# Two spectral layers on eight cores: the third stage reordered, its inverse transform on quarters of the TensorE array, padded products and an early bound in the second stage

**Profile.** One profiled execution on the slowest core, in us unless ns is written; L12 is line 12 of the kernel. 1 busy time (PEld: TensorE's weight loads), 2 busy tenths in 40 slices (PEclk: granted clock), 3 DMA queues, 4 the chain that ended last, 5 costly groups with the idle time before them and its releaser, 6 DMA issues. The chain is left out here.

```text
span 813.6 us, 17124 instructions; the slowest of 8 cores (785.4 to 813.6 us)
## 1 busy us (share of the span) xinstructions
PE 760.6 (93%) x6813; PEld 664.1 (82%) x6813; DVE 548.3 (67%) x1333; ACT 433.6 (53%) x905; POOL 148.5 (18%) x150
## 2 busy tenths in 40 slices
PE   4989989999999999789969988999999999999997
PEld 4889989999999999766645567987798779877964
DVE  3978878788878888956445758357735773577344
ACT  4867597667575816081002458267626762676243
POOL 2305050505050515652013500000000000000000
PEclk9999999999999999955557999999999999999999
DMA  8997356455473100087001347027612761263025
GB/s 256 330 312 211 137 144 194 128 185 174 139 201 112 53 2 1 2 249 159 1 0 24 88 133 233 2 84 266 212 61 91 259 222 51 97 254 145 12 108 203
DMA packets 36062, 112.63 MB, mean 138 GB/s; under 512 B 3216, under 2 KB 13200, under 8 KB 35856
## 3 DMA queue, kind: packets, MB, share of 16 engines
q1 hardware_dynamic: 35120, 109.92, 42.4%
q10 hardware_dynamic: 864, 1.62, 0.7%
HBM read 83.02 MB, written 25.17 MB: 133 GB/s over the span
## 5 line engine op out<-in xcount | busy, mean ns | idle before, releaser
L392 PE MATMUL ps<-fwd_scale,xring 128*128 128x128 f32 x1344 | 155.2, 278 | 3.5 <-DVE high_low L526 3.5
L392 PEld LDWEIGHTS ps<-fwd_scale,xring 128*128 128x128 f32 x1344 | 153.0, 194 | 4.0 <-issue 4.0
L312 ACT ACTIVATE high_low<-ps 128x504 f16<-128x504 f32 x192 | 108.7, 590 | 79.6 <-PE ps L460 44.7
L526 DVE SCALAR_TENSOR_TENSOR high_low<-high_low,ps 128x504 f16<-128x504 f16 x192 | 128.0, 669 | 0.0
L1183 DVE SCALAR_TENSOR_TENSOR high_low<-ps,small,high_low 64x504 f16<-64x504 f32 (+1 forms) x128 | 93.9, 740 | 49.5 <-ACT high_low L1093 35.2
L676 PEld LDWEIGHTS ps<-fwd_sb,xin 128*128 128x128 f32 x768 | 97.2, 194 | 33.2 <-issue 32.8
L363 POOL TENSOR_SCALAR region<-high_low 128x504 f16<-128x504 f16 x64 | 92.1, 1468 | 131.8 <-ACT high_low L312 131.8
L1142 PEld LDWEIGHTS ps<-region,high_low 128*128 128x128 f16 x1280 | 107.0, 99 | 5.2 <-DVE high_low L1183 3.3
L452 PE MATMUL ps<-high_low 128*128 128x192 f16 x512 | 107.5, 248 | 3.9 <-DVE high_low L526 2.9
L1142 PE MATMUL ps<-region,high_low 128*128 128x192 f16 x1280 | 107.8, 248 | 3.1 <-DVE high_low L1183 3.1
L454 PE MATMUL ps<-high_low 128*128 128x192 f16 x512 | 107.4, 248 | 0.0
(11 more groups left out here) (214 smaller groups left out, 1048.0 us busy)
## 6 DMA issues: line engine op xcount, KB each, us to landing
xring<-x_gram SPq DMA_DIRECT2D x96, 512.0 KB, 6.4
xin<-x_patch SPq DMA_DIRECT2D x32, 768.0 KB, 5.9
out<-staged SPq DMA_DIRECT2D x48, 512.0 KB, 3.0
high_low<-filter_rows SPq DMA_DIRECT2D x1, 3840.0 KB, 26.1
region<-WBp SPq DMA_DIRECT2D x12, 192.0 KB, 3.5
high_low<-filter_rows SPq DMA_DIRECT2D x2, 960.0 KB, 23.3
wts<-weights ACTq DMA_DIRECT2D x1, 1024.0 KB, 10.7
region<-WBp SPq DMA_DIRECT2D x4, 240.0 KB, 4.1
```

Of the source, the lines that this page charges most:

```text
L312: act.activation(high[:, 1:, first:first + CHB], psD[b % 4].rearrange("p (q a s) -> p s (q a)", a=2, s=SLOTS)[:, 1:, :], ACT.Copy, scale=1 ...
L392: mm = pe.matmul(psD[b % 4][:, P * q:P * (q + 1)], xring[:, i % XRING, 4 * (b % 2) + q, :], fwd_scale[:, t % 2, :] if t else fwd_chunk[:, ...
L526: dve.scalar_tensor_tensor(out=low[:, 1:, cols], in0=high[:, 1:, cols], scalar=-1.0 if b < B_BANKS else -2.0, in1=v[:, 1:, :], op0=ALU.mul ...
```

**Timings so far.**

| | us |
|---|---|
| three runs | 811.44, 811.63, 884.26; median 811.63 |
| the profiled execution, time | 815.38 |
| its span (core 3, the slowest) | 813.6 |
| spans of cores 0 to 7 | 786.5, 788.7, 785.4, 813.6, 808.6, 785.7, 807.2, 809.8 |
| mean granted clock of cores 0 to 7 | 0.971, 0.965, 0.971, 0.935, 0.940, 0.971, 0.940, 0.939 |
| busy: PE (matmul), DVE (VectorE), ACT (ScalarE), POOL | 760.6 (93%), 548.3 (67%), 433.6 (53%), 148.5 (18%) |
| PE busy on inverse matmuls (L1164, 192 instructions) | 98.9 |
| DVE on splitting pieces (L1183, 128) | 93.9 |

**Computes.**

```python
def conv(x, w_proj, fft_filter):              # P = 8, DIM = 192
    y = jnp.einsum('oc,bchw->bohw', w_proj, x)
    yp = y.reshape(b, c, H // P, P, W // P, P).transpose(0, 1, 2, 4, 3, 5)
    yp = jnp.fft.irfft2(jnp.fft.rfft2(yp) * fft_filter, s=(P, P))
    return yp.transpose(0, 1, 2, 4, 3, 5).reshape(b, c, H, W)
# gn: group norm, 32 groups of 6 channels; x is (4, 192, 256, 256), float32
x = x + conv(gn(x), L0_w_proj, L0_fft_filter)
x = x + conv(gn(x), L1_w_proj, L1_fft_filter)
```

**Patch.** In the third stage:

- The basis `inv_sb` is laid out by halves. One `invert` now handles two turns: four matmuls of 64 rows by 64 columns, each on another quarter of the array, 512 float32 columns each, in place of two matmuls on the whole array. `mixed` and the output layout are split by channel half to suit.
- ScalarE copies the even turns and finishes half of each inverse; VectorE copies the odd turns and finishes the other half. Before, ScalarE copied every turn and VectorE finished every inverse.
- `psM` shares banks with the pieces' `psF`, no longer with `psT` and `psO`. The last inverse of a tile runs after the second mixing unit of the next. The lag of turns behind pieces is 2, from 3; a part's pieces come in the order (2, 0, 1); the turn ring has 4 places, from 3.
- A store is four DMA issues of 64 partitions, from one.

In the second stage the 64-column halves of `quadB` become two full-width products with zero-padded weights, and the bound on the matrices is mostly worked out inside the quad loop, by the smallest group variance.

```diff
-        inv_sb = sb("inv_sb", [P, P])
+        inv_sb = sb("inv_sb", [P, SLOTS])
...
                     for i in range(2):
-                        pe.matmul(dst[CB * i:CB * i + CB, :], wpt[:, 0, CA:CH], a_row(2 * g + i), start=True, stop=False)
-                    pe.matmul(dst[:, CA:CH], wqb[:], CBk[:, g, CA:CH], start=False, stop=True).then_inc(quad_ready, 1)
+                        pe.matmul(dst, wqb[:, i, :], a_row(2 * g + i), start=(i == 0), stop=False)
+                    pe.matmul(dst[:, CA:CH], wqb[:, 2, :], CBk[:, g, CA:CH], start=False, stop=True).then_inc(quad_ready, 1)
+                    if g == 1:
+                        pe.wait_ge(max_made, 1)
+                        pe.transpose(ps_max, maxes[:], ident_sb[:, 0:P]).then_inc(max_turned, 1)
+                    if g == 5:
+                        pe.wait_ge(max_diag, 1)
+                        pe.matmul(ps_maxbc, ones[0:8, :], diag8[:], start=True, stop=True).then_inc(max_ready, 1)
...
-                dve.wait_ge(max_turned, 1)
-                link(dve, dve.tensor_reduce(max8[:], ps_max, AX.X, ALU.max))
-                dve.tensor_scalar(diag8[:], ident_sb[0:8, 0:8], max8[:], None, ALU.mult).then_inc(max_diag, 1)
-                make_rhs(2)
-                dve.wait_ge(max_ready, 1)
...
+                dve.wait_ge(lowest_root, 1)
+                link(dve, dve.reciprocal(lowest[:, 2:3], lowest[:, 1:2]))
+                link(dve, dve.scalar_tensor_tensor(out=top, in0=w1g1, scalar=lowest[:, 2:3], in1=w0g0, op0=ALU.mult, op1=ALU.add))
...
                 dve.tensor_scalar(wscale[:], R0INV, bound[:, 8:9], None, ALU.mult).then_inc(bound_made, 1)
+                make_rhs(2)
...
-        psM = [ps[:, i, 0:UNIT * CH] for i in range(4)]
+        psM = [ps[:, 4 + i, 0:UNIT * CH] for i in range(4)]
         psT, psO = ps[:, 0:2, :], ps[:, 2:4, :]
...
+        def stage(t):
+            if t == 0:
+                for p in range(PIECES):
+                    yield "piece", p
+                return
+            for p in range(LAG if t < OWN else 0):
+                yield "piece", p
+            for q in range(QUADS):
+                yield "turn", (t - 1) * QUADS + q
+                if q + LAG < PIECES and t < OWN:
+                    yield "piece", q + LAG
+                if q and q % 2 == 0:
+                    yield "invert", (t - 1) * PAIRS_Q + q // 2 - 1
+            if t == OWN:
+                yield "invert", t * PAIRS_Q - 1
+        def mixing(t):
+            for i in range(UNITS):
+                yield "unit", i
+                if t and i == LATE_INVERSE:
+                    yield "invert", t * PAIRS_Q - 1
...
-                def invert(m):
-                    pe.wait_ge(t_taken, m + 1)
-                    if m >= 2:
-                        pe.wait_ge(o_done, m - 1)
-                    pe.matmul(psO[:, m % 2, :], inv_sb[:], tring[:, m % TRING, :], start=True, stop=True).then_inc(inv_ready, 1)
+                def invert(n):
+                    pe.wait_ge(t_even_taken, n + 1)
+                    pe.wait_ge(t_odd_taken, n + 1)
+                    if n:
+                        pe.wait_ge(o_even, n)
+                        pe.wait_ge(o_odd, n)
+                    for h in range(2):
+                        for a in range(2):
+                            rows, cols = slice(SLOTS * a, SLOTS * (a + 1)), slice(SLOTS * h, SLOTS * (h + 1))
+                            mm = pe.matmul(psO[cols, a, :], inv_sb[rows], tring[rows, (2 * n + h) % TRING, :], start=True, stop=True)
+                    mm.then_inc(inv_ready, 1)
+                def piece(t, p):
+                    if t and p < 4:
+                        pe.wait_ge((mix_even, mix_odd)[p % 2], UNITS // 2 * t - 1 + p // 2)
+                    forward(pe, t, p)
```

More of the change, by code:

```diff
@@ L74 @@
 TWINS = ((0, 4), (4, 8), (8, 12), (12, GROUPS_K))
+TWIN_COPIES = 4
 PARTS = 8
@@ L82 @@
 XSCALE = 8.0
-LAG = 3
+LAG = 2
+LATE_INVERSE = 1
 XIN = 3
 STAGED = 5
-TRING = 3
+TRING = 4
 def slots_of(k):
@@ L167, in build @@
         quad_ready, quad_taken = sem("quad_ready"), sem("quad_taken")
-        max_made, max_turned, max_diag, max_ready, bound_made = (
-            sem(n) for n in ("max_made", "max_turned", "max_diag", "max_ready", "bound_made"))
+        max_made, max_turned, max_diag, max_ready, bound_made, lowest_made, lowest_root = (
+            sem(n) for n in ("max_made", "max_turned", "max_diag", "max_ready", "bound_made", "lowest_made", "lowest_root"))
+        groups_ready = sem("groups_ready")
         means_spread, bias_ready, diag_made = sem("means_spread"), sem("bias_ready"), sem("diag_made")
@@ L178, in build @@
         mix_ready, mix_even, mix_odd = sem("mix_ready"), sem("mix_even"), sem("mix_odd")
-        t_ready, t_taken, inv_ready, o_done = sem("t_ready"), sem("t_taken"), sem("inv_ready"), sem("o_done")
+        t_even_ready, t_odd_ready, t_even_taken, t_odd_taken = (
+            sem(n) for n in ("t_even_ready", "t_odd_ready", "t_even_taken", "t_odd_taken"))
+        inv_ready, o_even, o_odd = sem("inv_ready"), sem("o_even"), sem("o_odd")
         o_out = [sem(f"o_out{i}") for i in range(STAGED)]
@@ L666, in build, with piece_of @@
         EARLY_PIECES = 4
+        def piece_of(p):
+            return p // 3, (2, 0, 1)[p % 3]
         def forward(pe, t, p):
-            n, (u, h) = t * PIECES + p, divmod(p, 3)
+            n, (u, h) = t * PIECES + p, piece_of(p)
             part = t * PARTS + u
@@ L841, in _ @@
                 group_mean(pe, ps_gv1, VAR).then_inc(var1_grouped, 1)
+                for cols, first, dst in ((0, 0, ps_groups[:, 0:22]), (2, 4, ps_groups[:, 22:GROUPS])):
+                    for r in range(2):
+                        mm = pe.matmul(dst, VAR[:, r:r + 1].to_broadcast([P, P]), gm[:, cols + r, first:P:CPG][:, 0:dst.shape[-1]],
+                                       start=(r == 0), stop=(r == 1))
+                mm.then_inc(groups_ready, 1)
                 pe.wait_ge(fold_made, GROUPS_K)
@@ L909, in _ @@
                     rows = cols = slice(CB * i, CB * i + CB)
-                    ins = dve.tensor_scalar(wqb[rows, cols], w0t[rows, 1, CA:CH], R0[rows, 1:2], None, ALU.mult)
+                    dve.tensor_scalar(wqb[:, i, cols], w0t[:, 0, CA:CH], R0[:, 0:1], None, ALU.mult)
+                    ins = dve.tensor_scalar(wqb[rows, 2, cols], w0t[rows, 1, CA:CH], R0[rows, 1:2], None, ALU.mult)
                 ins.then_inc(wpt_made, 1)
@@ L925, in product @@
                     return dve.tensor_tensor_reduce(out, now, fold, factor, 0.0, ALU.mult, ALU.add, accum_out=total)
+                w0g0, w1g1, inv_r0, top = (bound[:, j:j + 1] for j in (0, 2, 5, 6))
                 for g in range(GROUPS_K):
@@ L942, in _ @@
                             acc[:, 1, g:g + 1]).then_inc(quad_taken, 1)
+                    if g == 2:
+                        dve.wait_ge(max_turned, 1)
+                        link(dve, dve.tensor_reduce(max8[:], ps_max, AX.X, ALU.max))
+                        dve.tensor_scalar(diag8[:], ident_sb[0:8, 0:8], max8[:], None, ALU.mult).then_inc(max_diag, 1)
+                    if g == 8:
+                        dve.wait_ge(max_ready, 1)
+                        link(dve, dve.tensor_copy(bound[:, 0:8], ps_maxbc))
+                        dve.tensor_tensor(w0g0, w0g0, bound[:, 1:2], ALU.mult)
+                        link(dve, dve.tensor_scalar(w1g1, w1g1, bound[:, 3:4], 1.0 / MAT_BOUND, ALU.mult, ALU.mult))
+                        link(dve, dve.scalar_tensor_tensor(out=top, in0=w0g0, scalar=float(CH), in1=inv_r0, op0=ALU.mult, op1=ALU.add))
+                        dve.tensor_tensor(w1g1, w1g1, top, ALU.mult)
+                        link(dve, dve.tensor_scalar(w0g0, w0g0, inv_r0, 1.0 / MAT_BOUND, ALU.add, ALU.mult))
                     if g == 3:
@@ L965, in _ @@
                 dve.wait_ge(var1_grouped, 1)
-                reciprocal_root(R1, root1_done, var1_eps, ps_gv1)
+                link(dve, dve.tensor_scalar(VE, ps_gv1, EPS, None, ALU.add))
+                dve.sem_inc(var1_eps, 1)
+                dve.wait_ge(groups_ready, 1)
+                link(dve, dve.tensor_reduce(lowest[:, 0:1], ps_groups, AX.X, ALU.min))
+                dve.tensor_scalar(lowest[:, 0:1], lowest[:, 0:1], EPS, TINY, ALU.add, ALU.max).then_inc(lowest_made, 1)
+                refine_root(R1, root1_done)
                 def make_rhs(g):
@@ L1031, in build @@
         centB = sb("centB", [P, HALF])
-        psM = [ps[:, i, 0:UNIT * CH] for i in range(4)]
+        psM = [ps[:, 4 + i, 0:UNIT * CH] for i in range(4)]
         psT, psO = ps[:, 0:2, :], ps[:, 2:4, :]
[L1034 to L1042, removed]
-        UNIT_ORDER = [*range(1, UNITS - 1), 0, UNITS - 1]
-        assert PIECES == QUADS and UNIT_ORDER.index(0) % 2 == 0
+        PAIRS_Q = QUADS // 2
+        UNIT_ORDER = [*range(1, UNITS - 1), 0, UNITS - 1]
+        assert PIECES == QUADS and UNIT_ORDER.index(0) % 2 == 0 and PIECES % 4 == 0
+        def stage(t):
[18 more added lines that the diff above has]
```

(190 more changed lines are left out.)

61 lines of the change are left out of this document (23 added, 38 removed).

**Estimate beforehand.** TensorE was taken to bound the third stage, with VectorE nearly full after the change. Three tiles 18, last tile 10, bound about 3 and pieces 1 sum to 32 us: 811.6 - 32 = 780 us, range 756 to 806.

**Effect.** New time over old: 0.959, so faster.

The changed kernel takes 777.0 and 778.4 us where the kernel before took 809.8 to 811.6 us: ratio 0.959, 95% interval [0.953, 0.965]. (Two more executions, at 796 us, are left out: in each, two cores of one die took about 20 us longer than the other cores, at a mean granted clock of 0.931 to 0.935, and no trace shows in which stage.) The spans of cores 0 to 7 are 772.3, 771.8, 773.1, 771.7, 775.2, 765.9, 772.4 and 766.0 us; their granted clocks lie between 0.963 and 0.975, where before four cores stood at 0.935 to 0.940.

What follows compares the result with a forecast made beforehand.

Steps and rivals of the forecast that it cites:

- the forecast's four terms: Third stage's three tiles 18 us, last tile 10, earlier bound about 3, finer release of pieces 1; sum 32 us.
- the padded products of the second stage: Second stage: given no time, as VectorE sets the pace there; may change how long some cores' clock stays at half.
- the step: Second stage, padded products: claimed they lie where VectorE sets the pace, so they were given no time.
- The quarters: Third stage: four quarters side by side, inverse of two turns 0.86 us from 1.72; at most 41 us; likely, not shown.
- The interleaved tiles: Third stage: VectorE (42 us a tile) takes much back from TensorE (43); 47 us from 53, 18 for three tiles.
- The last tile: Third stage, 24 quads without pieces: falls from 24 x 1.31 = 31 us to about 21, gaining 10 us.
- The early bound and the finer release of pieces: Earlier bound shortens ScalarE's 14.9 us wait for the scale by about 3 us; finer release of pieces gives 1.

**Why the prediction came near in time and was wrong in its parts.**

The forecast was 780 us, by 32 us less than before; about 778 was measured. The kernel became faster for two causes: on the slowest cores the second stage's quad loop no longer runs at half the clock (22.6 of the 38.4 us between the two profiled executions), and the three tiles of interleaved work in the third stage became 20.5 us shorter, mostly by the inverse on quarters of the array. The direction and the size were forecast, but of the forecast's four terms one was about as large as said, for another reason than given, one had the wrong sign, two small ones did not show, and the largest single cause of the gain had no term at all.

**The main cause, given no time.** The prediction gave the padded products of the second stage no time, because they lie where VectorE sets the pace; it added only that they might change how long the clock stays at half on some cores. More than half of the gain between the profiled executions is just that. In the kernel before the slowest core ran the quad loop at a granted clock of 0.50 (1.2 GHz), and there TensorE, not VectorE, set the pace: it was busy 8.00 of 8.00 us, VectorE 3.2 to 6.4, and the loop lasted until 416 us; on the changed kernel's slowest core it was over at 394, with VectorE busy 7.7 to 7.9 of 8.00 us in windows at a clock of 1.00. So VectorE sets the pace, as the step has it, only at the full clock. With the padded products alone in the old kernel the time fell from 809.6 to 793.1 us (ratio 0.979 [0.976, 0.983]); with them taken back from the changed kernel it rose to 798.0 us (0.984 [0.980, 0.989], against 0.959 with them). The sign was on the table ahead of the prediction: four cores of 807 to 814 us beside four of 785 to 789, with lower clocks. The time is the slowest core's, so a change that spares those cores the low clock is worth most of their distance: with the padded products alone the spans of all eight were 782.8 to 791.4 us. The Trainium skill, "TensorE: Matmul & The Clock Gate", section "What's actually happening", describes a gate that grants the clock by how busy TensorE has recently been. The trace agrees on the fall, which came where TensorE was busy 2 to 3 of 8 us. On the return it agrees only in part: with 64-column halves four cores of the kernel before kept TensorE fully busy at 1.2 GHz for over 40 us, while the other four were back at 2.4 GHz by 382 us in the same loop. Why full-width products bring 2.4 GHz back sooner, and on every core of the traced executions, is not settled; the runs show only that they do.

**The quarters: right mechanism, mis-sized term.** The prediction put the inverse of two turns at 0.86 us if four quarters ran side by side, 41 us less in all. They do overlap, but the four took 1.02 to 1.09 us, and the turn behind them 0.64 in place of 0.44: 0.51 us a pair was saved, not 0.86. With the whole-array inverse in the new order a pair went back from 3.89 to 4.38 us, every turn to 0.44, the three tiles from 224.0 to 238.7 us (244.5 before), and the time to 801.7 us. About 15 of the three tiles' 20.5 us are therefore the quarters'; about 6 belong to the new order. The Trainium skill, "TensorEngine Tiling (Array Packing)", section "Key Properties", says that changing the tiling mode drains TensorE; the 0.20 us more on the turn that follows the quarters, and only on that one, agrees.

**The interleaved tiles: right size, wrong engine.** The work of one tile interleaved with the turns of the tile before was forecast at 47 us a stretch, and the gain at 18 us for three tiles, on the ground that VectorE would take back what TensorE gained. The stretch took 47 us and the three tiles gave 20.5, but VectorE was busy for 37 of the 47 us and TensorE for 45.9. TensorE's own price made the 47: 12 pairs of 3.89 us.

**The last tile: the wrong step.** It was to fall from 31 to 21 us. It stayed at 2.60 us for a pair of quads, as two single quads of 1.30 had taken, and the stretch from the fourth mixing to the end grew by 3.2 us. With a single pair of inverse banks, an inverse (1.12) waited for VectorE, which had to finish the pair before (0.60) and then copy the odd turn (0.69). Issuing the inverse behind that turn took a pair to 2.11 us, and still the time did not move beyond its interval, 775.7 us: the four stores a pair, one every 0.63 us, then left 10.5 us behind the last finish. One store a pair for the four, with rows of 4 KB on 128 partitions, cut that tail to 3.3 us; whether fewer issues or longer rows did it is not shown. The Trainium skill, "DMA: Bandwidth & Descriptors", section "Rules for kernel authors", advises one transfer of 128 partitions over two on disjoint halves; the tail of 3.3 us with one store and of 10.3 to 11.3 with four agrees.

**The early bound and the finer release of pieces: no visible gain.** 4 us were forecast. ScalarE's wait for the scale did vanish, 14.9 us to none, but its idle time moved behind TensorE's products: 34.0 us in all before (19.1 of them behind the products), 34.6 after. From the last quad product to the first mixing unit it is 85.8 us on a core of the old kernel and 85.2 on one of the changed kernel whose mean clock in that stretch was the same, 0.92. Neither the bound nor the release of pieces was run by itself.

Summed as measured on the slowest cores: quads -22.6, up to mixing +1.5, three tiles -20.5, end +3.2, together -38.4 us in the profiled executions. That the forecast of 32 came near is luck: 22.6 us of the clock were left out, while 10 of the last tile and 4 of the bound and the pieces were counted that never came, and the two stretches they belong to even grew by 4.7; the three tiles gave 2.5 more than forecast.

**What to carry to other kernels.**

When the cores of one program differ in span, find the stretch in which they differ before any other term is summed: where the slow ones show the lower clock and a full TensorE, another form of the products there is worth a trial. Here full-width products, half of their weights zero, were worth 16 us of 810 on their own. A tile that loses its overlap partner has to be costed as a loop of its own, following its buffers through the engines, and the pace of its stores counted beside it. And a forecast that lands near its time is to be checked term by term: here it was errors of opposite sign that met.

**What the runs showed of the hardware.**

- Full-width float32 products with half of their weights zero ran the same loop at a higher granted clock than pairs of 64-column products: 0.92 to 0.95 on all eight cores of the old kernel with padding, 0.50 on six of eight in the changed kernel without it (350 to 394 us). On four cores of the kernel before, TensorE fully busy for over 40 us did not bring the clock back; on the other four it was back by 382 us.
- Four 64x64 float32 products of 512 columns on the four quarters took 1.02 to 1.09 us together where two on the whole array took 1.72, and the four transposes behind them took 0.64 us in place of 0.44.
- Stores of 128 KB, 64 partitions with rows of 2 KB, went out from one queue one every 0.63 us even where all their data lay ready: 13 in 8.25 us, about 200 GB/s. With 512 KB a store, 128 partitions with rows of 4 KB, some slices of about 1 us reached over 400 GB/s.
